# The mask's constants beside the queries, made by GpSimd instead of VectorE

### What is the reference?

```python
def attention(q, k, v, mask):               # q is layernorm(x), k = v = the context
    query, key, value = q @ w_q.T, k @ w_k.T, v @ w_v.T      # split into heads and key groups
    scores = einsum('bghnd,bgsd->bghns', query, key) / DH ** 0.5
    scores = where(mask, scores, finfo(float32).min)
    out = einsum('bghns,bgsd->bghnd', softmax(scores), value)
    return out.reshape(b, n, D) @ w_out.T

def experts(x):                             # x is layernorm(x) again
    s = (x @ Wq.T) @ keys.T                 # 64 experts, the 16 largest get softmax weights
    z = (x @ A.T).reshape(..., 64, 8) * gate[..., None]
    return z.reshape(..., 512) @ B.T * 2

x = x + tanh(g_xattn) * attention(layernorm(x), ctx, ctx, mask)
x = x + tanh(g_ffn) * experts(layernorm(x))
```

### Which lines change?

The two `mask_constant` operations leave VectorE's list and go into GpSimd's, between the fourth and the fifth key block of batch 0. The arithmetic is (mask - 1) * BIG before and mask * BIG - BIG after, on the same 64 x 1024 elements, read from the same one-byte mask. The semaphore counts are the same.

```diff
@@ in GpSimd's block
+            def mask_constant(g2):
+                pool.wait_ge(mask_in_s, 32)
+                rows = slice(CT * (1 - g2), CT * (2 - g2))
+                signal(pool.tensor_scalar(q_mask[rows, :, g2, :], maskT[rows, :].unsqueeze(1).to_broadcast([CT, DC, S]),
+                                          BIG, -BIG, ALU.mult, ALU.add), mask_ready, g2 + 1)
+
...
             first_keys(0, 2)
             first_keys(0, 3)
+            mask_constant(0)
+            mask_constant(1)
             first_keys(1, 0)
             first_keys(1, 1)
...
@@ in VectorE's block
-            def mask_constant(g2):
-                dve.wait_ge(mask_in_s, 32)
-                rows = slice(CT * (1 - g2), CT * (2 - g2))
-                dve.tensor_scalar(q_mask[rows, :, g2, :], maskT[rows, :].unsqueeze(1).to_broadcast([CT, DC, S]),
-                                  1.0, BIG, ALU.subtract, ALU.mult).then_inc(mask_ready, 1)
-
...
             keys_hi(1)
-            mask_constant(0)
             first_keys_lo(1)
             first_keys_lo(2)
             tile_stats(1, 1)
             queries(0, 0)
             tile_stats(1, 0)
-            mask_constant(1)
             first_keys_lo(3)
             queries(0, 1)
```

### What does the profiler show before the change?

The page is one execution under the profiler, slowest core; times in us unless marked ns, Lnnn a source line. Parts: engine busy times, 40 slices in busy tenths (PEclk is TensorE's granted clock), DMA queues, the critical chain, the costliest instruction groups (busy, mean ns, idle before and its releaser), DMA issues.

```text
span 180.4 us, 3610 instructions
## 1 busy us (share of the span) xinstructions
PE 164.5 (91%) x1320; PEld 145.5 (81%) x1320; DVE 157.0 (87%) x346; ACT 97.2 (54%) x180; POOL 69.4 (38%) x126
## 2 busy tenths in 40 slices
PE   5989968967779799999999999999999999999992
PEld 5979757956659598898799898987998889888971
DVE  1499999999959999999999999999999999849861
ACT  1189767587466537657368238725663375611210
POOL 7642889888889514840101028401010100101000
PEclk9999999999999999999999999999999999999999
DMA  5988103230010000100010000100100010000103
GB/s 198 274 300 352 59 25 133 98 131 29 0 62 0 0 4 0 58 4 0 0 60 4 0 0 25 37 0 0 60 4 0 2 62 0 4 0 0 58 0 116
DMA packets 5376, 9.72 MB, mean 54 GB/s; under 512 B 992, under 2 KB 1248, under 8 KB 5232
## 3 DMA queue, kind: packets, MB, share of 16 engines
q1 hardware_dynamic: 4496, 8.07, 12.7%
q10 hardware_dynamic: 864, 1.44, 2.2%
HBM read 7.41 MB, written 2.10 MB: 53 GB/s over the span
## 4 chain that ended last, share of the span: by engine, by line
PE 36%; DVE 12%; issue 1%; ACT 1%; POOL 0%; DVEq 0%; POOLq 0%
PE ps_m L231 6%; PE ps_m L233 5%; PE ps_m L232 5%; PE ps_t L1285 3%; PE ps_t L1222 3%; PE ps_m L1300 2%; PE ps_s L233 2%; PE ps_s L231 2%; PE ps_s L232 2%; PE ps_s L1266 1%; PE ps_s L1267 1%; DVE probs L834 1%; DVE smax L824 1%; DVE wq L918 1%; PE ps_s L1285 1%
## 5 line engine op out<-in xcount | busy, mean ns | idle before, releaser
L298 POOL TENSOR_SCALAR veps<-mv 128x1 f32<-128x1 f32 (+1 forms) x12 | 2.7, 226 | 58.1 <-DVE mv L912 56.9
L834 DVE TENSOR_TENSOR probs<-ps_s,smax 128x512 f32<-128x512 f32 x32 | 21.2, 681 | 0.3
L844 DVE TENSOR_REDUCE den<-probs 128x8 f32<-128x512 f32 x32 | 20.9, 675 | 0.4 <-ACT probs L502 0.3
L824 DVE TENSOR_REDUCE smax<-ps_s 128x8 f32<-128x512 f32 x32 | 21.1, 678 | 0.1
L1266 PE MATMUL ps_s<-kb_hi,q_both 128*128 128x256 f32 x64 | 17.7, 305 | 2.7 <-DVE q_both L784 1.0
L502 ACT ACTIVATE probs<-probs 128x512 f32<-128x512 f32 x32 | 19.0, 630 | 1.6 <-DVE probs L834 1.4
L231 PE MATMUL ps_m<-aw_hi,x2T_hi 128*128 128x288 f32 x56 | 17.2, 307 | 0.0
L508 ACT COPY pT<-ps_t 128x512 f32<-128x512 f32 x14 | 8.2, 587 | 16.0 <-PE ps_t L1285 15.9
L232 PE MATMUL ps_m<-aw_lo,x2T_hi 128*128 128x288 f32 x56 | 16.5, 295 | 0.0
L233 PE MATMUL ps_m<-aw_hi,x2T_lo 128*128 128x288 f32 x56 | 16.5, 295 | 0.0
L1267 PE MATMUL ps_s<-kb_lo,q_mask 128*128 128x256 f32 x64 | 16.2, 282 | 0.0
(11 more groups left out here) (177 smaller groups left out, 508.6 us busy)
## 6 DMA issues: line engine op xcount, KB each, us to landing
out_x<-x SPq DMA_DIRECT2D x8, 256.0 KB, 2.0
x<-in_x SPq DMA_DIRECT2D x3, 512.0 KB, 11.6
w_raw<-in_woT SPq DMA_DIRECT2D x1, 1024.0 KB, 11.1
w_raw<-in_aT SPq DMA_DIRECT2D x4, 256.0 KB, 3.1
w_raw<-in_bT SPq DMA_DIRECT2D x4, 256.0 KB, 3.0
wq<-in_wqT SPq DMA_DIRECT2D x2, 256.0 KB, 8.0
wq<-in_wqT ACTq DMA_DIRECT2D x2, 256.0 KB, 8.4
x<-in_x SPq DMA_DIRECT2D x1, 256.0 KB, 3.0
```

Source lines behind the costliest of these rows:

```text
L824: dve.reduce_max(smax[:, j, :], score_bank[j][:].rearrange("p (h s) -> p h s", s=CT), AX.X) \
L834: dve.tensor_tensor(bank_probs(t, j).rearrange("p g (h s) -> p g h s", s=CT), score_bank[j][:].rearrange("p (g h s) -> p g h s", g=2, s=CT ...
L844: ins = dve.reduce_sum(den[:, 2 * (j // 2):2 * (j // 2) + 2, (j % 2) * HG:(j % 2 + 1) * HG], bank_probs(t, j).rearrange("p g (h s) -> p g ...
```

### What were the times without the change?

| | |
|---|---|
| median of 3 runs | 182.07 us (182.04 to 183.2) |
| the profiled execution | 182.24 us, of which the span is 180.4 us |
| TensorE matmuls busy | 164.5 us (91%) |
| VectorE busy | 157.0 us (87%) |
| ScalarE busy | 97.2 us (54%) |
| GpSimd busy | 69.4 us (38%) |
| granted TensorE clock | 1.00 of full speed over the span |

### What did the forecast say?

The prediction took three engines as tightly coupled, with GpSimd's in-order queue setting the waits at 47.09 and 51.55 us. Its 2.2 us lag was added whole: 182.07 + 2.2 = 184.3 us, range 183.2 to 185.0 us.

### What happened to the run time?

Run time went up by 1.1%.

The changed kernel takes 184.33 us (184.27 to 184.35 in four runs) against 182.06 us: a ratio of 1.0106, 95% interval 1.0084 to 1.0128 (the ratio is formed from all executions; the quotient of the two medians alone is 1.0125). Measured once more on another chip the ratio was 1.0104 (1.0087 to 1.012). The change makes the kernel slower by about 1%, 1.6 to 2.3 us; the intervals lie on both sides of 1.01, so they don't say whether it is more or less than 1%.

The account below looks back on a forecast made before the run.

Parts of the forecast that it names:

- GpSimd's own list: GpSimd's in-order queue, lengthened by two operations, makes both waits at 47.09 and 51.55 us come 2.2 us later.
- GpSimd never idles behind them: After the added operations GpSimd has no idle time to absorb the 2.2 us lag before the wait at 47.09 us.
- The two operations: Two added GpSimd operations on 64x1024: 2.2 us with gaps, from 2.16 us for two identities of as many columns.
- The lag of GpSimd's list: Second four key blocks, root of the second batch at 21.69 us and weight splits behind it move by 2.2 us.
- the scores of batch 1: TensorE starts them at 47.09 us upon GpSimd's low key block; predicted to come 2.2 us later.
- The first scores: TensorE started them at 19.91 us; waiting for constants ready near 21.3 us, they start 1.4 us later.
- the first row maximum: VectorE's first row maximum, behind the first scores, comes about 1 us later.
- VectorE's relief: Two operations of about 0.68 us, 1.4 us, leave VectorE ahead of the first row maxima; it can't use this.
- No catching up afterwards: Behind the two late waits TensorE is busy 15.70 of 16 us, with no room to catch up.

### Why was the prediction right, and where it was not?

**The outcome and its cause.** Moving the two mask constants from VectorE into GpSimd's list between the fourth and the fifth key block made the kernel about 1% slower: 184.33 us against 182.06, ratio 1.0106 (1.0084 to 1.0128). The forecast was 184.3 us and slower by over 1%; that it is slower is shown, that it is over 1% is not. The cause is that GpSimd works through everything behind the key blocks later. Its value block of batch 0 (the masked copy of the values) starts at 33.30 us instead of 31.73, and everything behind it follows in its list, up to the scores of batch 1 (48.91 against 47.09 us) and the second normalisation (53.39 against 51.55 us). From the value block to the end the changed kernel, the one before and the variants tried take the same 148.7 to 149.0 us, in eight of nine traces; the ninth lost 1.0 us near 60 us, where two of VectorE's operations were slow.

**Two chains, not one, make the value block late.** The prediction named one, GpSimd's own list, lengthened by the two operations. A kernel that only has two such operations more, unused, takes 184.64 us against 182.21, so the longer list is enough. But the prediction also said that GpSimd never idles behind them, and that step failed: at 33 us it waits for ScalarE's copies of the value products. They come late because the first scores wait for the constants (TensorE idle 1.46 us), so VectorE's first row maximum is late; VectorE then works almost without a gap up to the tokens of batch 1 that TensorE and ScalarE wait for, and the value copies stand behind these in ScalarE's list. Before, they began 8.96 us behind the first row maximum, and 8.96 or 8.97 us behind it in four of the other traces. In the remaining four VectorE has to wait once more, for scores that stand behind transposes of tokens normalised with GpSimd's late root (0.90 us in the changed kernel). With the first scores held back alone, and GpSimd's list untouched, the kernel takes 183.58 us, ratio 1.0058, and in its trace GpSimd waits 1.32 us for the copies. In the changed kernel the copies come 0.5 us behind GpSimd's own list in one trace and just ahead of it in the other.

Making GpSimd's own list 1.28 us shorter therefore changed nothing (184.37 us with and without it, on one chip); making it shorter and keeping TensorE busy in front of the first scores, which keeps its clock up, gave 183.41 us, half of the loss of 1.9 us on that chip. In the trace of that kernel the copies come last (1.01 us of idling) and the value block is 0.66 us later than before: 0.51 us of it is the later first row maximum, 0.16 us VectorE's wait for the scores behind the late root. That split is read from one trace of each kernel, which don't begin alike (see the last section); no run took these two away.

**The sizes.** The two operations were taken at 2.2 us from GpSimd's identities of the same width, and took 2.17 to 2.30. The lag of GpSimd's list was put at the same 2.2 us; counted from the first key block it was 1.86 us at the root (22.93 less 15.92, against 21.69 less 16.54), and 1.69 us in a second trace. The key blocks themselves had become faster, 0.48 us each, where one beside VectorE's second constant had taken 0.93 us before:

```profile
18.96 0.93 POOL L322 TENSOR_SCALAR kb_hi<-k_hi,head_of_four 128x256 fp32r<-128x256 f32 x1
```

So 0.3 to 0.5 us came back. At the scores of batch 1 the delay was predicted as 2.2 and measured as 1.82 us in one trace and 1.76 in the other. The first is a sum that the prediction didn't see: the root was only 1.24 us later than before, because the key blocks began 0.62 us earlier in that execution, the wait for the copies added 0.33 us up to the value block, and 0.25 us came behind it. In the second the key blocks began as before and GpSimd's own list came last, as the prediction has it. The medians differ by 2.27 us on the first chip and 1.90 on the other. The right 184.3 us is thus partly luck, while its direction is not. The first scores were to start 1.4 us later and the first row maximum about 1 us: in the two traces it was 0.98 and 1.43 us, and 0.56 and 1.44 us.

**VectorE's relief was worth nothing**, as predicted: its 1.4 us turned into 2.14 us of idling for the first scores.

**The lower clock was not foreseen.** In the profiled execution before, the granted clock was 1.00 throughout; after, it stood at 0.50 from about 22 to 29 us in one trace and for about half as long in another, at nearly the same total time (184.31 and 184.18 us). It isn't the change's alone: on the second chip seven of nine executions of the kernel before also have a mean clock under 1.00 (0.987 to 0.998). It stretched the value products of the changed kernel from 1.05 to 1.75 us and from 1.06 to 1.88 us, but the copies hardly felt that: they began 3.57 us behind VectorE's low part of the transposed tokens, and 3.55 before. What counted were the slower transposes and scores, for which VectorE waited 0.90 us. With TensorE kept busy in front of the first scores, and nothing else altered, the kernel took 1.0082 (1.0055 to 1.0109) of before, against 1.0106 without, which doesn't separate. Two single traces of executions that began alike give a size: copies at 30.62 us instead of 31.61, value block at 32.80 instead of 33.30. Where GpSimd's own list came last, in the other trace of the changed kernel, the low clock cost nothing at the value block.

**No catching up afterwards**, as predicted: TensorE is busy 15.71 of the 16 us behind 64 us, and 15.70 before.

### What carries over to other kernels?

An engine at 38% of the span can still be the one that every other engine waits for in one stage; what an operation costs there is read from the stretch in which it lies, and a full list of one engine passes its delay on. Where an engine's list seems to run without gaps, look for waits that end almost at once (0.19 us here): they can be a second chain as long as the first, and then shortening the first alone brings nothing (184.37 us with 1.28 us of GpSimd's work and without it). Moving work into an engine's idle time need not be free either: with the two constants in GpSimd's idle time in front of the key blocks, which was long enough, the kernel still took 183.58 us against 182.21, as VectorE's operations beside them took up to 1.52 us instead of 0.68 and TensorE waited for them.

### What did the runs show of the hardware that was not expected?

- VectorE and GpSimd slowed each other in two pairs of operations that overlapped. VectorE's subtraction of two SBUF tensors (128x512) took up to 1.52 us beside GpSimd's mask constants, 1.07 us where it began beside GpSimd's identities, and 0.68 us in the other three cases before; in the other direction a GpSimd key block took 0.93 us beside VectorE's second mask constant, where the median of the eight is 0.48. The Trainium skill, page "SBUF — State Buffer", section "Who interferes with whom", states that a VectorE instruction with two SBUF inputs contends with a GpSimd instruction that reads SBUF, and that this contention is an exclusive lock on a port pair that the two engines share. The first pair agrees with this rule: both engines read SBUF, and 0.68 grew by up to 0.84 us beside operations of 1.36 us. In the second pair VectorE's instruction has a single tensor input; no run here shows why GpSimd's took longer beside it.
- TensorE's clock fell to half (from 2.4 to 1.2 GHz) by about 22.2 us in one trace of the changed kernel, after an idle time of 1.46 us, and by about 21.5 us in the other, after one of 1.43 us; it was back at 1.00 near 29 and near 25 us. With 24 small bf16 matmuls in the gap it stayed at 1.00. The length of an idle time alone doesn't decide: with the first scores held back the clock fell after 1.26 us, which stood right behind eight small matmuls (16x64), and an idle time of 1.36 us at 27 us of the same trace, behind the value products, left it at 1.00.
- The same kernel starts in two ways: ScalarE's first copy of tokens began at 8.15 us in one trace of the changed kernel and at 8.78 us in the other, and the other kernels show the same two values. They go with TensorE's first 60 matmuls (128x128, bf16, all from 2.09 us on): these took 6.21 to 6.27 us in the four traces that start late and 4.84 to 5.53 us in the five that start early. The value block came at 33.30 and 33.33 us all the same. In the early one VectorE's first row maximum was 0.88 us ahead, and the copies stood 1.01 us further behind it. Both traces with TensorE kept busy are of the early kind and the trace before is of the late one, so how much of what the kernel with the shorter list and TensorE kept busy gained (183.41 against 184.37 us) is the clock's and how much the early start's stays open.
